# Blanking the rows' memory from SyncE's queue, in pieces between other transfers, instead of from ScalarE's

**Profiler page.** How to read it: one execution, slowest core, us unless ns; L and a number is a source line. 1 busy time by engine, 2 the same in 40 slices (tenths; PEclk the granted TensorE clock), 3 DMA queues, 4 the chain that set the end, 5 groups by cost and what they waited for, 6 DMA issues and landing times. The chain is left out here.

```text
span 1795.8 us, 38770 instructions
## 1 busy us (share of the span) xinstructions
PE 1494.1 (83%) x11652; PEld 1172.7 (65%) x11652; DVE 1260.8 (70%) x3823; ACT 1227.1 (68%) x2152; POOL 977.7 (54%) x1772
## 2 busy tenths in 40 slices
PE   0019999999814999999999999999999898888882
PEld 0006656666613888887888887778888787777761
DVE  1008989889714788787888888788888787666662
ACT  0005444444305988887888888788888788999992
POOL 1001566666771455554555555455555457788776
PEclk9999989889857999999999999999999999999996
DMA  9997001111104677666567765657676556766751
GB/s 389 415 416 296 16 26 63 63 63 51 29 31 152 199 229 226 214 196 199 173 206 241 232 213 175 205 180 227 211 230 217 196 181 172 186 186 182 194 140 9
DMA packets 194735, 324.47 MB, mean 181 GB/s; under 512 B 46445, under 2 KB 126655, under 8 KB 194528
## 3 DMA queue, kind: packets, MB, share of 16 engines
q1 hardware_dynamic: 154496, 240.05, 42.2%
q10 hardware_dynamic: 12768, 58.41, 7.9%
q0 software_dynamic: 27264, 23.54, 5.8%
HBM read 218.99 MB, written 108.71 MB: 182 GB/s over the span
## 5 line engine op out<-in xcount | busy, mean ns | idle before, releaser
L1252 DVE TENSOR_TENSOR hl<-hg,hh 128x1024 fp32r<-128x1024 f32 x336 | 409.1, 1221 | 221.8 <-ACT hh L1185 221.8
L1179 ACT ACTIVATE hg<-ps_h,bb 128x512 f32<-128x512 f32 x672 | 437.8, 683 | 137.5 <-PE ps_h L1491 134.2
L1185 ACT ACTIVATE hh<-hg 128x1024 fp32r<-128x1024 f32 x336 | 355.3, 1057 | 2.8
L1107 POOL DMA_INDIRECT regions<-nrow,posi x252 | 296.1, 1175 | 112.0 <-issue 62.2
L1489 PE MATMUL ps_h<-xTh,w1b 128*128 128x512 f32 x672 | 288.7, 430 | 2.8 <-DVE xTl L1268 1.4
L1491 PE MATMUL ps_h<-xTh,w1b 128*128 128x512 f32 x672 | 266.7, 397 | 0.0
L1506 PE MATMUL ps_y<-hh,w2b 128*128 128x512 f32 x672 | 266.4, 396 | 0.0
L1490 PE MATMUL ps_h<-xTl,w1b 128*128 128x512 f32 x672 | 266.0, 396 | 0.0
L1504 PE MATMUL ps_y<-hh,w2b 128*128 128x512 f32 x672 | 265.5, 395 | 0.0
L1505 PE MATMUL ps_y<-hl,w2b 128*128 128x512 f32 x672 | 264.4, 394 | 0.0
L1520 PE MATMUL ps_q<-ir,yb 128*128 128x140 f32 (+2 forms) x1008 | 152.9, 285 | 22.5 <-DVE nrow L1289 13.9
(11 more groups left out here) (218 smaller groups left out, 2743.6 us busy)
## 6 DMA issues: line engine op xcount, KB each, us to landing
w1b<-w_split SPq DMA_DIRECT2D x168, 512.0 KB, 4.5
w2b<-w_split SPq DMA_DIRECT2D x168, 512.0 KB, 4.4
regions<-zero ACTq DMA_DIRECT2D x14, 4074.0 KB, 36.3
row<-regions SPq DMA_DIRECT2D x84, 294.0 KB, 4.3
w_split<-wst SPq DMA_DIRECT2D x32, 512.0 KB, 5.1
wr<-in_L_ffn_w_dram SPq DMA_DIRECT2D x32, 256.0 KB, 4.5
x<-in_L_attn_x_dram SPq DMA_DIRECT2D x16, 256.0 KB, 11.3
out_dram<-x SPq DMA_DIRECT2D x16, 256.0 KB, 2.3
```

The lines of the kernel that those rows point to most:

```text
L1107: g.indirect_dma_start(out=regions[layer % 2], out_offset=bass.IndirectOffsetOnAxis(ap=posi[r % 2][:, b:b + 1], axis=0), in_=nrow[r % 2][: ...
L1179: a.activation(hg[c // 2 % PAIRS][:, c % 2 * TILE:(c % 2 + 1) * TILE], ps_h[c % BANKS][:], ACT.Gelu, bias=bb[n % 4][k // FC][:, k % FC:k % ...
L1185: a.activation(hh[j % PAIRS][:], hg[j % PAIRS][:], ACT.Identity).then_inc(hi, 1)
L1252: v.tensor_tensor(hl[n][:], hg[n][:], hh[n][:].bitcast(F32), ALU.subtract).then_inc(lo, 1)
```

**Old kernel.**

| what | us |
|---|---|
| median of 3 runs | 1796.92 |
| lowest and highest | 1795.76, 1800.61 |
| the profiled execution | 1797.55 |
| its span, first to last instruction | 1795.8 |
| TensorE busy | 1494.1 (83%) |
| VectorE busy | 1260.8 (70%) |
| ScalarE busy | 1227.1 (68%) |
| GpSimd busy | 977.7 (54%) |

**Computes.**

```python
x = x + layernorm(attention(layernorm(x), wqkv, wo))   # linear, causal attention, 16 heads of 8
x = x + layernorm(moe(layernorm(x), ...))              # 4 layers
...
# one layer of moe: for each token the two best of four experts
vals, idx = top_k(softmax(x @ rw + rb), 2)             # weights of the two, made to sum to 1
xe = layernorm(x) * g[e] + b[e]
h  = gelu(xe @ w1[e] + b1[e])                          # 128 -> 512
y  = h @ w2[e] + b2[e]                                 # 512 -> 128
x  = sum over the two of vals * (x + y)
```

**Change tried.** The 14 pieces leave ScalarE's program. SyncE's program issues them. It loads tiles 1 to 3 of x and the first raw weights first, waits for the tile of zeros, and then issues a piece of region 0 and a tile of x in turn (tiles 4 to 10), and then tiles 11 to 15. The pieces of region 1 are issued in the loop over the tiles, one after each of the copies of x1 of tiles 0 to 6; in the turn of tile 5 the piece comes behind the stores and loads of the weights. Size, source, target and semaphores of the pieces stay as they are, and so do all waits for them.

```diff
--- before.py
+++ after.py
@@ -210,9 +210,14 @@
                 sp.dma_start(rows[LNG:LNG + 16, :], ln_g.rearrange("l e h -> (l e) h")).then_inc(s_small, 16)
                 sp.dma_start(rows[LNB:LNB + 16, :], ln_b.rearrange("l e h -> (l e) h")).then_inc(s_small, 16)
                 sp.dma_start(rows[B2:B2 + 16, :], b2.rearrange("l e h -> (l e) h")).then_inc(s_small, 16)
-                for t in range(1, NT):
+                def x_in(t):
                     sp.wait_ge(s_x, t * 16)
                     sp.dma_start(blocks(x1[:, t * TILE:(t + 1) * TILE]), x_t[t]).then_inc(s_x, 16)
+
+                def blank_rows(q, y):
+
+                    flat = regions[q].rearrange("r w -> (r w)").rearrange("(y z p n) -> y p z n", y=ZEROS // ZBATCH, z=ZBATCH, p=P)
+                    sp.dma_start(flat[y], zero[:].unsqueeze(1).to_broadcast([P, ZBATCH, zero.shape[-1]])).then_inc(s_regions[q], 16)
 
                 def raw_weights(g):
                     wait(sp, s_wrest, 2 * g)
@@ -224,7 +229,15 @@
                     sp.dma_start(w1d[0, g], wst1[:].bitcast(F32)).then_inc(s_wst, 16)
                     sp.dma_start(w2d[0, g], wst2[:].bitcast(F32)).then_inc(s_wst, 16)
 
+                for t in range(1, 4):
+                    x_in(t)
                 raw_weights(0)
+                sp.wait_ge(s_pool0, 1)
+                for y in range(ZEROS // ZBATCH):
+                    blank_rows(0, y)
+                    x_in(4 + y)
+                for t in range(4 + ZEROS // ZBATCH, NT):
+                    x_in(t)
                 for l in range(1, L):
                     sp.dma_start(w1all[:, (l - 1) * E * F:l * E * F].rearrange("h (e f) -> h e f", e=E),
                                  w1[l].rearrange("e h f -> h e f")).then_inc(s_w1all, 16)
@@ -237,6 +250,8 @@
                         store_weights(g)
                         if g + 1 < E:
                             raw_weights(g + 1)
+                    if t < ZEROS // ZBATCH:
+                        blank_rows(1, t)
                 sp.wait_ge(s_prefill, NT * 16)
 
             @block.gpsimd
@@ -668,10 +683,6 @@
                     a.activation(den[:], ps_a[:], ACT.Identity, bias=epsc[:, 0:1]).then_inc(a_den, 1)
 
                 act.wait_ge(s_pool0, 1)
-                for q in range(2):
-                    flat = regions[q].rearrange("r w -> (r w)").rearrange("(y z p n) -> y p z n", y=ZEROS // ZBATCH, z=ZBATCH, p=P)
-                    for y in range(ZEROS // ZBATCH):
-                        a.dma_start(flat[y], zero[:].unsqueeze(1).to_broadcast([P, ZBATCH, zero.shape[-1]])).then_inc(s_regions[q], 16)
                 evacuate(0, 0)
                 for t in range(NT + 1):
                     body(t)
```

**Effect.** Faster: a run takes 5.4% less time than it did.

| what | us |
|---|---|
| changed kernel, median of 4 runs | 1701.4 (1698.15 to 1704.1) |
| before, median of 4 runs | 1798.76 (1795.76 to 1801.19) |
| ratio, 95% interval | 0.9459 (0.9434 to 0.9483) |
| changed kernel, profiled execution | 1704.1, span 1702.3 |

The kernel is faster by 5.4%, some 97 us by the medians, 93.5 us by the two profiled executions. About 22 us are missing.

The account below looks back on a forecast made before the run. ScalarE's issuing of blanking transfers, paced by DMA bandwidth, was taken to bound the start. 1797.55 - 119.2 + 1.5 (split wait) + 2 (clock) = 1681.9, said as 1682 us; own range 1675 to 1688, full range 1674 to 1700.

Parts of the forecast that it names:

- What bounded the start: ScalarE's program start: issuing 14 blanking transfers takes 124.76 us; without them tile 0's xnT starts 119.2 us earlier.
- x was early enough: Loads of x tiles 4 to 10, one each turn of 10.4 us, come far ahead of attention bodies of about 20 us.
- the first scatter: GpSimd's first scatter of rows, at 103.1, finds region 0 ready at 88: 15 us to spare, no cost.
- the wait at the second split: ScalarE at 169.05 waits for raw weights landing at about 170: 1 to 2 us, between nothing and 6.
- the end of piece 4: SyncE's queue: region 1's piece 4, ahead of the stores and second raw load, is in the queue until 163.
- seven turns: SyncE's queue: region 0's pieces and x tiles alternate at 10.4 us a turn, 73 us from 15.5 to 88.
- Five turns of copy and piece: SyncE's queue after w1all and w1s: copies of x1 and region 1's pieces take 5 x 10.4 us, until 163.
- the load on compute: Attention beside full DMA queues for some 150 us: taken as no cost, at most 2%, 3 us.
- Its first: Rival: SyncE's queue runs dry, turns take 13.3 us, scatter waits 6 and split 15; 1703 us; chance 0.19, in part or whole.
- The Trainium skill's rule: Supports the no-change rival: issuing from another engine saves only sequencer time, usually small; about 1797 us, chance 0.02.
- clock drops: TensorE after its gap at the second split: lower granted clock, 2 us added.

Follow-up runs that it names:

- experiment 4: Changed kernel, but ScalarE waits for region 0 to be blanked ahead of its first evacuation; 1763.0 us, one run.
- experiment 1: Changed kernel, but region 1's pieces follow the copies of tiles 6 to 12, not 0 to 6; median 1689.2 us, ratio to before 0.9406.
- experiment 9: The kernel of experiment 1 again, in the same rounds as experiment 8; median 1685.8 us, ratio to before 0.9378.
- experiment 8: The changed kernel as it is, measured again in the same rounds as experiment 9; median 1700.1 us, ratio to before 0.9455.
- experiment 7: Changed kernel, but region 1's pieces come one each after the copies of tiles 12 to 14, four after tile 15; median 1696.4 us, ratio 0.942.

**Why the prediction was wrong.**

**Right.** What bounded the start, and that it would be given back: 118.67 against 119.2. Seven issues cost 52 us and fourteen 125, as for a queue that holds two pieces and a bit. x was early enough. Region 0 was ready at 98.2 (75.48 and 22.7 to landing), 9 us ahead of the first scatter, which came at 107.5 where 103.1 was forecast; 15 us of room were forecast.

**Wrong: the wait at the second split, 1.5 us taken, 6 as its bound, 22.65 measured.** The place, the cause and who stands behind it were as described; the size was not. The term was the end of piece 4, at 163, and it ended at 187.8 (162.24 and 25.6 to landing). The 24.8 us between have three parts. The loads of x ended 11 us later (111.4 against 100.6): seven turns took 86.3 us from the first piece's issue (12.56 to 98.9), the first 13.2 and the others about 12.0, where 73 were forecast, less a start 3 us earlier. `w1all` and `w1s` were through at 128.4 (113.88 and 14.5 to landing), 17.0 us after the last x tile's issue instead of 10.4: 6.6 more. Five turns of copy and piece took 59.4 for 52: 7.4 more. Two of the causes stood in the trace of before and were misread. 10.34 us was the median pace of ScalarE's issues, while a turn lasted as long as its slowest DMA engine (the stretch from 96 to 99 us above): the first and last piece landed at 15.3 and 155.4 (2.7 and 12.6, 117.1 and 38.3), thirteen pieces in 140.1, or 10.8 each, and an x tile's own turn beside them took 11.3. And `w1all` with `w1s` had taken 15.8 us before too (160.2 to 176.0, by the landing of `w1s`, 14.1 after 161.9), not the 10 that their bytes give. The third, 1.0 us of each turn, came only with attention beside the transfers (experiment 4); before had but two such turns, of 10.6 and 12.0 us.

**Wrong too, but small: the load on compute, taken as nothing, with 3 us as its bound.** The changed kernel's profiled execution lost 3.8 us by tile 3 and had them back by tile 5, with a higher granted clock; that the gain is whole at tile 5 is partly luck. Experiments 1 and 9, without the wait, took 336.1 and 333.5 us from x1 of tile 0 to that of tile 15, where 329.7 stood before: 6.3 and 3.7 lost. So the reading of the earlier trace rows, more matmuls in the window with more DMA, did not carry over.

**The range.** Its own upper end doesn't add up: 1682 has 1.5 of wait and 2 of clock in it, and with 6 of wait, 3 of contention and 2 more of clock it comes to 1691, not 1688. The result lies above either.

**The rivals.** Its first gave 1703, near the result by luck and for another reason: it let the queue run dry, and the DMA share of 1.03 and the scatter without a wait show that it did not. The Trainium skill's rule ("DMA: Bandwidth & Descriptors", Issuing engines are not separate DMA queues) that another issuing engine saves only the sequencer's time, usually small, does not fit here on "small", as the prediction had it: ScalarE's issues took 124.76 us, and the start moved by 118.67 without them. Part of them came back on SyncE, which stood up to 9.84 us in one issue.

**What stays open.** For clock drops 2 us were taken, and the bodies behind the wait lost 2.9 in the profiled execution. But runs of one kernel differ by 4 to 12 us here, and why the medians of experiments 8 and 9 are closer than their profiled executions is not settled.

**What to carry to other kernels.**

A transfer that is large against its queue costs the engine that issues it, here 124.76 us. Moving it to the engine that only issues transfers was right, but what stood behind it on that queue then waited for whole pieces. So list what comes behind with its due time, stores as well as loads, and put the bulk after it. To time a queue, take landings from first to last, not the median of the issues, and keep more slack than the sum's own error over that many turns. Spread bulk over work that has room for it: at the end of a stage it became the wait again (experiment 7).

**What the runs showed that was not expected.**

TensorE stood idle with nothing to wait for while the queues were full. In the changed kernel it stands 2.34 us in body 1, and no semaphore ends that; the DMA queues of 44 to 48 us show a fetch of instructions in that gap:

```profile
47.61 0.60 PE L711 MATMUL ps_a<-ident,xn 128*128 128x128 f32 x4 [2.34 <-issue]
```

```profile
q1 hardware_dynamic: 624, 1.53, 100.8%
q8 instruction: 1, 0.02, 1.7%
```

Such gaps of 1 to 2.3 us, some in the middle of a run of equal matmuls, came once to four times in each kernel that blanks beside attention's first bodies, and not in the kernel before nor in experiment 4. The body with the gap took 23.3 us for 19.9 in the changed kernel. That instructions came late is the likely cause and fits the rows, but isn't shown: the kernel before fetches in packets of the same size without such a gap, and no run took the fetch away by itself.
